# Four-stage sequence kernel: the attention norm's statistics moved to the first stage, fewer TensorE products in the second

## The chip, the cores and the metric

The kernel runs on one core of a Trainium2 chip. The metric is the device time of one execution in microseconds (us). Of several runs the median is taken.

## The reference, cut to what matters

The input is `x` of 16 sequences x 512 positions x 128 features. Four blocks follow one another. Each normalises its input over the features (mean and variance, no weights) and adds its result to `x`:

```python
x = x + mixer(layernorm(x))         # softplus(n@W1+b1) * n * sum((n@W2+b2)*(n@W3+b3))
x = x + ffn(layernorm(x))           # binarised weights, gelu, 128 -> 512 -> 128
x = x + attention(layernorm(x))     # 16 heads of 8; KV = k (outer) v; Y = q . cumsum(KV); Y @ projection
x = x + experts(layernorm(x))       # top 2 of 8 experts, 128 -> 512 -> 512 -> 128, gelu
```

`cumsum` runs over all 512 positions of a sequence. The experts work on all 8192 rows, each sent to two experts.

## The kernel before, in words

Everything is written by hand per engine: TensorE (PE), VectorE (DVE), ScalarE (ACT), GpSimd (POOL) and SyncE (SP) each have their own program, in the order in which it is written, and wait on semaphores. The 16 sequences stay in SBUF in `xres`, as 4 tiles of 128 positions each (`T = 4`). There are three stages.

**Stage one, mixer and FFN** (`mixer_ffn(i, u)` on each engine, some 33 to 199 us). Step `i` works on five sequences at once, each at another point of its way: `pipeline(engine, lead, tail, body, early)` writes the first `lead` steps out, loops over the middle ones in pairs, and writes the last ones out. In step `i` DVE does, in this order: `mixer_y` of sequence i-2 (lines 1424 and 1427, which need ACT's softplus), the normalised input `xn` of sequence i (`ln_apply` of stream 0, line 442), the statistics of sequence i+1 (stream 0) and of i-2 (stream 1) (line 400), `mixer_z` (1408), the small moment operations of both streams (408 to 426, with 1415 and 1419 in between), the FFN's result added to `xres` (1460), and `ln_apply` of stream 1 (442, into `xn2`). POOL does the mixer's residual add (`x_of(j)`, line 684), which stream 1's statistics need, and the power -1/2 of each variance (`ln_power`, line 435), one per stream and step, for which the `ln_apply` waits. PE's transposes (1022), mixer (1060) and FFN products (1069, 1075, 1080) follow, ACT copies, makes the softplus (843 to 850, with a table load at each end) and the gelus (837).

The moments are made from the 6 numbers that `bn_stats` leaves for a tile (count, mean and sum of squares of the even and of the odd elements), by six DVE instructions:

```python
dve.tensor_tensor(both[v], stats[v][:, :, 1:3], stats[v][:, :, 4:6], ALU.add)             # L408
dve.tensor_tensor(diff[v], stats[v][:, :, 1], stats[v][:, :, 4], ALU.subtract)            # L409
dve.tensor_scalar(nmean[:, v, :], both[v][:, :, 0], -0.5, None, ALU.mult)                 # L417
dve.tensor_scalar(var[:, v, :], both[v][:, :, 1], 1.0 / D, EPS, ALU.mult, ALU.add)        # L418
dve.scalar_tensor_tensor(diffsq[v], diff[v], 0.25, diff[v], ALU.mult, ALU.mult)           # L419
dve.tensor_tensor(veps[:, v, :], var[:, v, :], diffsq[v], ALU.add)                        # L426
```

**Stage two, attention and routing** (`attend_route(n, v)`, some 200 to 460 us). Step `n` does the attention of sequence i = n-1, prepares that of i+1, chooses the experts for sequence r = i-2, and sends the rows of sequence i-3 to their places in HBM. DVE's share, in order: statistics of r (line 400), the aggregation of the two norms (1555: `bn_aggr` for sequence i+1's attention norm and for r's), the masked states (1481), the one-hot choices, the products of q with the running sums (`query`, 1489) and their sums (`query_sum`, 1498), and between them the norms' polishing (1566 to 1580), the places (1534 to 1547), one outer product of k and v (523), the projection's add (1503), the statistics for sequence i+2's attention norm (400) and the top 8 (1510, 1516). `row_numbers` (1547) ends in `idx`, for which the row transfers wait. Once, in step 15, `choose_leader` (1586 on) stands ahead of it. PE makes the running sums over the positions as products with a triangle of ones (1161), `ranks` (1176: 14 small products per sequence), `transpose_y` (1129 and 1130: the intra-tile part of y brought to features x positions by a product with the identity, and the masked states' part, summed in PSUM), the projection (1138), q, k and v (1114), the scores (1168) and `states` (1149: k times v summed over earlier tiles). POOL makes three of the four outer products of a sequence (523) and issues eight indirect row transfers (711), in this order: outer products 1 and 2, six transfers, outer product 0 of the next sequence, two transfers:

```python
outer(i, u, 1); outer(i, u, 2)
scatter(i - 3, 1 - u, range(BEFORE_OUTER))
outer(i + 1, 1 - u, 0)
scatter(i - 3, 1 - u, range(BEFORE_OUTER, SCATTERS))
```

The inverse root for both norms of this stage comes from ACT (`seeds`: a logarithm, an exponential, and two scalings), polished by DVE, and ACT makes the normalised tiles (`normalise`, line 896).

**Stage three, the experts** (from some 463 us), is a long run of PE products on tiles of 256 rows; its first tiles stand interleaved with the end of stage two. The change does not touch it, except for the aggregation of the last two routing norms.

## Time and profile before

| | us |
|---|---|
| three runs | 1105.52, 1106.86 (median), 1108.99 |
| the profiled execution's own time | 1105.3 |
| its span, first to last instruction | 1103.7 |
| PE busy | 1042.5 (94%) |
| DVE busy | 856.2 (78%) |
| POOL busy | 564.4 (51%) |
| ACT busy | 557.1 (50%) |
| mean granted clock of PE | 0.978 of full |

"Busy" leaves out the issue of instructions and of transfers, so an engine can have no free time at less than 100%. A row of the timeline has the start, the duration, engine, line, operation, what it writes and reads, the number of merged instructions, and in brackets how long the engine stood idle before it and what ended that. Durations of neighbours overlap by their latency, so the price of an instruction is read from its start to the next one's start. A row of the chain has a start, the time until the next link, and the link.

### The profile page before, as it was taken

The page shows a single profiled execution, that of the slowest core. Times are in us where ns is not written, and L with a number is a line of the kernel's source. Part 1 is how long each engine was busy: PE and PEld are TensorE (multiplying, and loading weights), DVE is VectorE, ACT ScalarE, POOL GpSimd, SP SyncE. Part 2 cuts the span into 40 slices and gives each one's busy share as a digit, 9 for nine tenths or more (in the row PEclk, how much of TensorE's full clock was granted, in tenths as well). Part 3 has the DMA queues.
Part 4 walks back from the last instruction along what each step waited for, and adds up shares of the span by engine and source line. Part 5 has one row for each costly group of instructions (what it writes and reads, how often), then busy time and mean ns, then how long its engine had stood idle before and what let it go on. Part 6 is the DMA issues. An engine that isn't in the chain of part 4 may idle for free.

```text
span 1103.7 us, 25600 instructions
## 1 busy us (share of the span) xinstructions
PE 1042.5 (94%) x7495; PEld 903.5 (82%) x7495; DVE 856.2 (78%) x2777; ACT 557.1 (50%) x1263; POOL 564.4 (51%) x623
## 2 busy tenths in 40 slices
PE   2699999999999999889899999999999999999994
PEld 1477776666666666689899999999999999999994
DVE  5799996699999999967567686776776776776663
ACT  2488887445545545444344454454544444544442
POOL 3233332447888887756544545445445444444343
PEclk8699999999999999899999999999999999999998
DMA  5100000001111111434332433324233323322221
GB/s 154 42 1 0 0 1 0 1 20 49 42 56 53 39 53 51 122 75 94 89 47 40 93 54 48 84 41 91 48 51 74 49 50 73 52 30 30 30 29 15
DMA packets 76434, 54.43 MB, mean 49 GB/s; under 512 B 7925, under 2 KB 70601, under 8 KB 76361
## 3 DMA queue, kind: packets, MB, share of 16 engines
q0 software_dynamic: 26176, 26.89, 14.3%
q1 hardware_dynamic: 50184, 26.66, 8.9%
q8 instruction: 34, 0.56, 0.2%
q14 instruction: 40, 0.32, 0.1%
HBM read 26.90 MB, written 26.62 MB: 48 GB/s over the span
## 4 chain that ended last, share of the span: by engine, by line
PE 79%; DVE 8%; ACT 4%; issue 3%; POOL 3%; DMA 2%; DVEq 0%; POOLq 0%; ACTq 0%; SPq 0%
PE ps L1249 11%; PE ps L1251 11%; PE ps L1250 11%; PE ps L1161 9%; PE ps L1114 4%; PE ps L1069 3%; PE ps L1241 3%; PE ps L1274 3%; PE ps L1243 3%; PE ps L1242 3%; PE ps L1276 3%; PE ps L1275 3%; PE ps L1149 2%; PE ps L1022 2%; PE ps L1230 1%
## 5 line engine op out<-in xcount | busy, mean ns | idle before, releaser
L1249 PE MATMUL ps<-g1h,wh 128*128 128x256 f32 x1072 | 314.4, 293 | 3.0 <-ACT region L963 2.2
L1251 PE MATMUL ps<-g1h,wl 128*128 128x256 f32 x1072 | 302.5, 282 | 0.0
L1250 PE MATMUL ps<-g1l,wh 128*128 128x256 f32 x1072 | 302.1, 282 | 0.0
L758 POOL DMA_INDIRECT out_dram<-region,ids_cur x134 | 212.7, 1588 | 150.2 <-DVE region L1694 111.8
L1249 PEld LDWEIGHTS ps<-g1h,wh 128*128 128x128 f32 x1072 | 202.4, 189 | 4.5 <-issue 2.4
L1250 PEld LDWEIGHTS ps<-g1l,wh 128*128 128x128 f32 x1072 | 202.9, 189 | 0.0
L1251 PEld LDWEIGHTS ps<-g1h,wl 128*128 128x128 f32 x1072 | 202.3, 189 | 0.0
L711 POOL DMA_INDIRECT dispatched<-xrow,idx x128 | 131.4, 1026 | 50.5 <-issue 31.8
L968 ACT ACTIVATE region<-ps,ebias 128x256 f32<-128x256 f32 x67 | 31.9, 476 | 240.9 <-PE ps L1276 240.9
L957 ACT ACTIVATE region<-ps,ebias 128x256 f32<-128x256 f32 x268 | 113.0, 475 | 70.1 <-PE ps L1243 69.6
L1161 PE MATMUL ps<-region,tri 128*128 128x512 f32 x256 | 122.0, 599 | 2.0 <-DVE region L1489 1.5
L1681 DVE TENSOR_TENSOR g2l<-region,g2h 128x256 fp32r<-128x256 f32 x268 | 115.2, 430 | 9.2
L1681 DVE TENSOR_TENSOR g1l<-region,g1h 128x256 fp32r<-128x256 f32 x268 | 114.0, 426 | 9.3
L963 ACT ACTIVATE region<-ps,ebias 128x256 f32<-128x256 f32 x268 | 105.2, 474 | 15.7 <-PE ps L1251 15.0
L523 POOL TENSOR_TENSOR region<-region 128x1024 f32<-128x1024 f32 x48 | 93.1, 1957 | 36.8 <-ACT region L867 36.1
L1679 DVE CAST g2h<-region 128x256 fp32r<-128x256 f32 x268 | 83.0, 310 | 17.0 <-ACT region L963 15.7
L1489 DVE TENSOR_TENSOR region<-ps,region 128x512 f32<-128x512 f32 x128 | 85.7, 682 | 6.9 <-PE ps L1161 6.8
L1674 DVE TENSOR_TENSOR xl<-ps,xh 128x256 fp32r<-128x256 f32 x67 | 28.5, 425 | 70.7 <-ACT xh L950 70.7
L1679 DVE CAST g1h<-region 128x256 fp32r<-128x256 f32 x268 | 77.5, 289 | 5.4 <-PE ps L1251 3.7
L1694 DVE COPY region<-ps 128x256 f32<-128x256 f32 x67 | 28.4, 424 | 68.1 <-PE ps L1282 63.4
L749 POOL COPY ids_cur<-ids_mid 128x2 int32<-128x2 int32 x67 | 13.7, 204 | 129.8 <-DMA out_dram<-region,ids_cur 129.7
L435 POOL TENSOR_TENSOR rstd<-veps,neghalf 128x4 f32<-128x4 f32 x33 | 36.1, 1095 | 85.5 <-DVE veps L426 85.5
(213 smaller groups left out, 2382.1 us busy)
## 6 DMA issues: line engine op xcount, KB each, us to landing
region<-dispatched SPq DMA_DIRECT2D x67, 132.0 KB
wraw<-in_L_ffn_W_dram POOLq DMA_DIRECT2D x24, 256.0 KB, 4.0
dispatched<-padrow SPq DMA_DIRECT2D x36, 132.0 KB
xres<-in_L_attn_x_dram SPq DMA_DIRECT2D x16, 256.0 KB, 2.9
out_dram<-xres SPq DMA_DIRECT2D x16, 256.0 KB, 2.4
wraw<-in_L_ffn_W_dram POOLq DMA_DIRECT2D x6, 512.0 KB, 4.2
out_dram<-region,ids_cur POOLq DMA_INDIRECT x134, 3.4
dispatched<-xrow,idx POOLq DMA_INDIRECT x128, 2.4
```

Of the source, the lines that this page charges most:

```text
L523: return engine.tensor_tensor(kv[KV_OF[t]].rearrange("p (h e d) -> p h e d", e=HD, d=HD), k4.to_broadcast([P, NH, HD, HD]), v4.to_broadcas ...
L711: pool.indirect_dma_start(out=xdisp, out_offset=bass.IndirectOffsetOnAxis(ap=idx[u][:, k, t:t + 1], axis=0), in_=xrow[u][:, t, :], in_offs ...
L758: pool.indirect_dma_start(out=out, out_offset=bass.IndirectOffsetOnAxis(ap=ids_cur[:, s:s + 1], axis=0), in_=yout[:, s, :], in_offset=None ...
L957: act.activation(g1f[:, c, :], l1_ps[c % 2][:, :], ACT.Gelu, bias=ebias[p][:, c:c + 1])\
L963: act.activation(g2f[:, c, :], l2_of(g, c), ACT.Gelu, bias=ebias[p][:, EC + c:EC + c + 1])\
L1161: pe.matmul(cum_ps[half][:, :], tri[:, :], kv[KV_OF[t]][:, half * HALF:half * HALF + HALF], start=True, stop=True).then_inc(k_cum, 1)
L1249: pe.matmul(bank, wh[p][:, at2:at2 + P], g1h[:, k, :], start=(k == 0), stop=False)
L1250: pe.matmul(bank, wh[p][:, at2:at2 + P], g1l[:, k, :], start=False, stop=False)
L1251: last = pe.matmul(bank, wl[p][:, at2:at2 + P], g1h[:, k, :], start=False, stop=(k == EC - 1))
L1489: dve.tensor_tensor(prod[t % 2][:, half * HALF:half * HALF + HALF].rearrange("p (h e d) -> p h e d", e=HD, d=HD), cum_ps[half][:, :].rearr ...
L1679: dve.tensor_copy(gh[:, c, :], gf[:, c, :]).then_inc(hi, 1)
L1681: dve.tensor_tensor(gl[:, c, :], gf[:, c, :], gh[:, c, :].bitcast(F32), ALU.subtract).then_inc(lo, 1)
```

## The change

Six edits. (a) The attention norm's statistics of sequences 0 to 15 are made in stage one: DVE's step i makes them for sequence i-4 just after its FFN add, POOL raises them to the power at the head of step i+1, DVE makes the shift there and keeps both for all sequences in `rstdk` and `shiftk`. (b) Stage two loses this norm's statistics, its half of the aggregation, and its part in ACT's seeds; ACT's `normalise` reads the kept values. (c) In stage one, four `bn_aggr` and one add take the place of the six moment instructions of each stream. (d) DVE's stage-one order: the statistics of stream 0 and `mixer_z` move ahead of `ln_apply` of stream 0, whose place was right behind `mixer_y`. (e) `transpose_y` uses PE's transpose mode for the intra part, first, and adds the states' part after it. (f) `states` takes three wide products for six, `ranks` five for fourteen. The loops of DVE and POOL write out six steps ahead and five behind.

```diff
+            pool.memset(notyet[:, :], -1.0)
...
-        def ln_halves(dve, *norms):
...
+        def ln_moments_of(dve, v, n):
+            wait_apart(dve, consts, (ln_stats[v], n + 1), *([(ln_done[v], n)] if not isinstance(n, int) or n else []))
+            for t in range(T):
+                last = dve.bn_aggr(aggr[:, v, t, :], stats[v][:, t, :])
+            last.then_inc(ln_moments[v], 1)
+
+        def ln_variance(dve, v, n):
+            dve.wait_ge(ln_moments[v], n + 1)
+            dve.tensor_scalar(veps[:, v, :], aggr[:, v, :, 1], EPS, None, ALU.add).then_inc(ln_veps[v], 1)
...
+            def attention_power(m, u):
+                pool.wait_ge(k_veps, m + 1)
+                pool.tensor_tensor(rstdk[:, rows(m * T, T)], vepsk[u][:, :], neghalf[:, 0, :], ALU.pow)\
+                    .then_inc(k_rstd, 1)
             def mixer_ffn(i, u):
                 j = i - 2
+                if live(i - 5):
+                    attention_power(i - 5, 1 - u)
                 if live(j):
                     wait_apart(pool, consts, (a_y, j + 1))
...
-            pipeline(pool, 4, 2, mixer_ffn, early=2)
+            pipeline(pool, 6, 5, mixer_ffn, early=2)
...
-            def normalise(step, v, n, x, dst, *free):
+            def normalise(i, dst):
-                wait_apart(act, consts, (ln_shift, step), (xT_done[v], n - 1), *free)
+                wait_apart(act, consts, (k_shift, B), (xT_done[0], B + i - 1))
...
                 for t in range(T):
                     o = yT_ps[:, t * P:t * P + P]
+                    last = pe.matmul(o, yat[u][:, t, :], ident[:, :], start=True, stop=(t == 0), is_transpose=True)
                     if t > 0:
-                        pe.matmul(o, smask[u][:, t - 1, :], qT[u][:, t * P:t * P + P], start=True, stop=False)
-                    last = pe.matmul(o, yat[u][:, t, :], ident[:, :], start=(t == 0), stop=True)
+                        last = pe.matmul(o, smask[u][:, t - 1, :], qT[u][:, t * P:t * P + P], start=False, stop=True)
...
-                for t in range(1, T):
-                    for s in range(t):
-                        last = pe.matmul(sy_ps[:, (t - 1) * D:t * D], qkv[u][:, s, D:2 * D], qkv[u][:, s, 2 * D:3 * D],
-                                         start=(s == 0), stop=(s == t - 1))
+                for s in range(T - 1):
+                    last = pe.matmul(sy_ps[:, s * D:3 * D], qkv[u][:, s, D:2 * D],
+                                     qkv[u][:, s, 2 * D:3 * D].unsqueeze(1).to_broadcast([P, T - 1 - s, D]),
+                                     start=(s == 0), stop=(s == T - 2))
...
-                for t in range(T + 1):
-                    for s in range(min(t + 1, T)):
-                        last = pe.matmul(rank_ps[:, t * NE:t * NE + NE], (before if s == t else ones_bf)[:, :],
-                                         chosen[u][:, s, :], start=(s == 0), stop=(s == min(t, T - 1)))
+                for s in range(T):
+                    pe.matmul(rank_ps[:, s * NE:(T + 1) * NE], ones_bf[:, :],
+                              chosen[u][:, s, :].unsqueeze(1).to_broadcast([P, T + 1 - s, NE]), start=(s == 0), stop=False)
+                pe.matmul(rank_ps[:, 0:T * NE], notyet[:, :], chosen[u][:, :, :], start=False, stop=True)\
+                    .then_inc(r_rank, 1)
...
+            def attention_statistics(m, u):
+                wait_apart(dve, consts, (f_x, m + 1))
+                for t in range(T):
+                    last = dve.bn_stats(statsk[:, t, :], x_of(m)[:, t, :])
+                last.then_inc(k_stats, 1)
+                wait_apart(dve, consts, (k_stats, m + 1))
+                for t in range(T):
+                    last = dve.bn_aggr(aggrk[u][:, t, :], statsk[:, t, :])
+                last.then_inc(k_aggr, 1)
+                dve.wait_ge(k_aggr, m + 1)
+                dve.tensor_scalar(vepsk[u][:, :], aggrk[u][:, :, 1], EPS, None, ALU.add).then_inc(k_veps, 1)
+
+            def attention_shift(m, u):
+                dve.wait_ge(k_rstd, m + 1)
+                dve.scalar_tensor_tensor(shiftk[:, rows(m * T, T)], rstdk[:, rows(m * T, T)], -1.0,
+                                         aggrk[u][:, :, 0], ALU.mult, ALU.mult).then_inc(k_shift, 1)
...
                 if live(i - 2):
                     mixer_y(i - 2, u)
+                if normed(i + 1):
+                    ln_statistics(dve, 0, i + 1, x_normed(i + 1),
+                                  loaded(i + 1, 1 - u) if live(i + 1) else (f_x, 1))
+                if live(i - 1):
+                    mixer_z(i - 1, 1 - u)
                 if normed(i):
                     after(dve, a_y, i - 1)
                     ln_apply(dve, 0, i, x_normed(i), xn[u], 2)
...
                 if normed(i + 1):
-                    ln_variance(dve, (0, i + 1))
+                    ln_variance(dve, 0, i + 1)
+                if live(i - 4):
+                    attention_statistics(i - 4, u)
+                if live(i - 5):
+                    attention_shift(i - 5, 1 - u)
...
-                norms = (live(i + 1) or live(r)) and not opens(n)
                 if live(r):
                     ln_statistics(dve, 1, B + r, x_of(r), (k_x, r + 1))
-                if norms:
-                    aggregate(*[(v, B + k) for v, k in ((0, i + 1), (1, r)) if live(k)])
+                    aggregate(r)
...
-                if live(i + 2):
-                    ln_statistics(dve, 0, B + i + 2, x_of(i + 2), (f_x, B))
```

## Rows read from the trace of the kernel before

**Rows 1.** Busy time per engine by stretch: span, PE, PEld, DVE, ACT, POOL, clock, DMA.

```profile
54.90:181.40 126.50, 124.17 (x736) 91.83 (x735) 118.58 (x484) 107.65 (x144) 44.35 (x38) 1.00 0.00 0
...
252.70:431.20 178.50, 178.50 (x1013) 119.08 (x1012) 173.66 (x582) 89.32 (x233) 154.36 (x121) 1.00 0.15 50
...
458.00:465.00 7.00, 6.59 (x43) 6.16 (x44) 6.01 (x30) 3.51 (x9) 4.89 (x8) 0.56 0.17 47
```

**Rows 2.** DVE's timeline: a step of stage one, and the start of an early one.

```profile
103.56 0.69 DVE L1424 SCALAR_TENSOR_TENSOR region<-region 128x512 f32<-128x512 f32 x1
...
105.45 2.09 DVE L442 TENSOR_SCALAR xn<-xres,nmean,rstd 128x128 f32 x4
107.47 1.63 DVE L400 BATCH_NORM_STATS2 stats<-xres 128x6 f32 x8
109.02 0.86 DVE L1408 TENSOR_TENSOR region<-ps,bcat 128x320 f32<-128x320 f32 x2
109.81 0.15 DVE L408 TENSOR_TENSOR both<-stats 128x8 f32<-128x8 f32 x1
...
111.79 1.12 DVE L442 TENSOR_SCALAR region<-xres,nmean,rstd 128x128 f32 x4
112.82 0.16 DVE L426 TENSOR_TENSOR veps<-var,diffsq 128x4 f32<-128x4 f32 x1
113.47 0.69 DVE L1424 SCALAR_TENSOR_TENSOR region<-region 128x512 f32<-128x512 f32 x1 [0.49 <-ACT region L850]
...
54.90 0.69 DVE L1424 SCALAR_TENSOR_TENSOR region<-region 128x512 f32<-128x512 f32 x1 [3.14 <-ACT region L850]
```

**Rows 3.** POOL's timeline in the same steps.

```profile
105.68 1.26 POOL L684 TENSOR_TENSOR xres<-xres,region 128x512 f32 x1 [0.58 <-DVE region L1427]
...
113.05 1.01 POOL L435 TENSOR_TENSOR rstd<-veps,neghalf 128x4 f32<-128x4 f32 x1 [1.38 <-DVE veps L426]
```

**Rows 4.** DVE's timeline where one norm is aggregated alone, at the end of stage two.

```profile
459.96 0.87 DVE L400 BATCH_NORM_STATS2 stats<-xres 128x6 f32<-128x128 f32 x4
460.93 0.38 DVE L1555 BATCH_NORM_AGGREGATE aggr<-stats 128x2 f32<-128x6 f32 x4
461.35 0.17 DVE L1747 TENSOR_SCALAR veps<-aggr 128x4 f32<-128x4 f32 x1
```

**Rows 5.** The chain late in stage one: PE's FFN products, one step apart.

```profile
163.63 1.78 PE ps L1069 x4
...
173.16 1.78 PE ps L1069 x4
```

**Rows 6.** POOL's groups over ten steps of stage two (264.79 to 427.29 us).

```profile
L711 POOL DMA_INDIRECT dispatched<-xrow,idx x80 | 82.2, 1028 | 21.6 <-issue 17.0 <-ACT region L867 3.0 <-PE ps L1161 1.5
...
L523 POOL TENSOR_TENSOR region<-region 128x1024 f32<-128x1024 f32 x31 | 60.2, 1960 | 0.5
```

**Rows 7.** The chain through one step of stage two.

```profile
391.28 1.54 PE ps L1149 x12
...
393.25 1.72 PE ps L1161 x4
394.97 0.33 PE ps L1176 x14
...
395.86 0.22 PE ps L1130 x2
...
396.97 1.88 PE ps L1161 x4
```

**Rows 8.** The timeline at the step of `choose_leader`: POOL's two products, DVE's first instruction.

```profile
427.29 3.86 POOL L523 TENSOR_TENSOR region<-region 128x1024 f32<-128x1024 f32 x2
...
430.10 1.08 DVE L1586 TENSOR_TENSOR seen<-carry,ecap 128x8 f32<-128x8 f32 x1
```

**Rows 9.** POOL's timeline between the stages.

```profile
200.22 5.77 POOL L523 TENSOR_TENSOR region<-region 128x1024 f32<-128x1024 f32 x3 [12.61 <-ACT region L867]
```

**Rows 10.** The chain at the end of stage two.

```profile
459.52 0.43 PE ps L1130 x2
```

More of the change, by code:

```diff
@@ L653, in _ @@
                                pattern=[[1, P]], channel_multiplier=-1)
-            pool.affine_select(out=before[:, :], in_=ones_bf[:, :], compare_op=ALU.is_gt, fill=0.0, base=0,
-                               pattern=[[1, P]], channel_multiplier=-1)
+            pool.affine_select(out=notyet[:, :], in_=notyet[:, :], compare_op=ALU.is_ge, fill=0.0, base=0,
+                               pattern=[[-1, P]], channel_multiplier=1)
             pool.affine_select(out=blockmask[:, :, :], in_=blockmask[:, :, :], compare_op=ALU.is_ge, fill=0.0,
@@ L903, in normalise_rows @@
                 act.activation(xrow[u][:, :, D].bitcast(I32), ids[:, rows(r * T, T)], ACT.Copy)
-                normalise(step, 1, B + r, x_of(r), xrow[u])
+                wait_apart(act, consts, (ln_shift, r + 1), (xT_done[1], B + r - 1))
+                for t in range(T):
+                    last = act.activation(xrow[u][:, t, 0:D], x_of(r)[:, t, :], ACT.Identity, bias=shift[:, t:t + 1],
+                                          scale=rstdr[:, t:t + 1])
+                last.then_inc(ln_done[1], 1)
             def attend_route(n, v):
@@ L908, in attend_route @@
                 r = i - 2
-                if (live(i + 1) or live(r)) and not opens(n):
-                    seeds(n, i + 1, r)
+                if live(r):
+                    seeds(n, r)
                 if live(r) and not live(i):
-                    normalise_rows(n, r, u)
+                    normalise_rows(r, u)
                 if live(i - 1):
```

176 lines of the change are left out of this document (73 added, 103 removed).

## The prediction

> **What bounds the kernel now.** I read the stretches first, then the chain of waits for each, then the timelines where it changes engine. The change touches the first 463 us only; the experts behind them are left as they are.
>
> *Stage one.* From 54.9 to 181.4 us lie 13 steps, 126.50 us or 9.73 each, with DVE busy 118.6 of them [rows 1]. A step of DVE starts with `mixer_y` (103.56) and the next one starts at 113.47, after only 0.49 us of waiting for ACT; the reader is to see that DVE has hardly a free moment [rows 2]. Two instructions of one form differ: four normalised tiles take 1.12 us for stream 1, but 2.09 for stream 0 [rows 2]. The slow ones start at 105.45, and POOL's residual add runs from 105.68 for 1.26 us [rows 3]: DVE stands still beside it. PE's products are 9.53 us apart late in the stage [rows 5], so PE, too, has only 0.2 us to spare.
>
> *Stage two.* The chain runs through PE almost alone, which suggests that each product saved is time saved. POOL speaks against it. In ten steps of 16.25 us (162.5 us), its 80 row transfers take 82.2 us and 21.6 us of issue gap (the engine names beside that gap are of its usual 0.3 us, not of waits), and its outer products some 58.8 (30 of the 31 that the row counts): 162.6 in all [rows 6]. POOL has no free time there. The join is visible in the chain: the running sum of a first tile takes 1.72 us, the one behind POOL's outer product 1.88 [rows 7]; the 0.16 is PE waiting for POOL. PE alone would need 16.1, POOL needs 16.25.
>
> **The change part by part.**
>
> *The loop of stage one.* I add up DVE's new step from starts of one instruction to starts of the next. `mixer_y` 1.89, statistics of stream 0 0.78 (half of 107.47 to 109.02), `mixer_z` 0.79, `ln_apply` of stream 0 1.03, as stream 1's runs from 111.79 to 112.82 [rows 2]. The 1.0 us stall goes: POOL's add starts some 0.2 us after `mixer_y` and takes 1.26, and DVE meanwhile does 1.57 us of statistics and `mixer_z`. Then statistics of stream 1 0.78. From their end to the start of `ln_apply` of stream 1 the path is: aggregation and add, 1.39 from statistics to `veps` less the 0.78 [rows 4], so 0.61; hand-over to POOL 0.23 (112.82 to 113.05), the power 1.01 [rows 2, 3], and 0.1 back (an estimate, half of the hand-over). That is 1.95; before, 109.81 to 111.79, it was 1.98 [rows 2]. The six moment instructions were hidden by the power of the other stream, so that replacing them saves nothing on this path: DVE now waits some 0.3 us for POOL where it worked. `ln_apply` 1.03 and `veps` 0.1. New at the end: the attention norm, 1.39 to its `veps` [rows 4], the add and the shift 0.1 each: 1.59. The sum is 9.95; call it 9.9, since a wait's tail overlaps what follows. Against 9.73, 13 steps cost +2.2 us.
>
> What this rests on: the other engines must fit into 9.9. PE's 9.53 do. The path from `ln_apply` of stream 1 over PE and ACT to the next `mixer_y` is started about 1.0 us earlier in the step (7.2 us after its start; now 111.79 less 103.56, 8.2), so ACT's lateness of 0.49 goes [rows 2]. The normalised tile of stream 0 comes 4.5 us after the step's start instead of 3.9; PE takes it in order behind its FFN products, so I cost that at nothing while PE has 0.4 us to spare. Bounds: 9.53 from below (PE), 10.9 from above (the stall stays). POOL has one power more, 1.01 to 1.4, in a step in which it is busy for 3.4 of 9.73 [rows 1]; I cost it at nothing because DVE needs its result a step later. Queued behind it on POOL stands the residual add, for which DVE's statistics of stream 1 wait: that is the cover which could fail (rival three).
>
> *The early steps.* Before 54.9 us the attention norm is not yet due, and DVE waits 3.14 us for ACT [rows 2], so the path counts: the stall of 1.0 goes, the rest of the order is worth 0.1 the other way. -0.9, between -1.2 and 0.
>
> *The start and the join.* One more memset ahead of everything: +0.15. After the last FFN add DVE needs 1.39 for the last attention norm, POOL 1.01 for its power plus the hand-overs, and only then do POOL's first outer products begin, which now start at 200.22 [rows 9]: they move by some 2.2 us. Before, the second sequence's norm (statistics, seeds, polish) made PE wait at the same place; that wait goes. The one takes the other's place: +0.1, between -0.8 and +1.5.
>
> *Stage two until POOL is full.* POOL's transfers begin with the first `idx`, at 252.7 [rows 1]. Up to there PE and DVE decide. PE saves two records of 0.11 in each of four transposes' places, half of a pair of 0.22, so 0.44 a step; 14 rank products take 0.33 and five should take some 0.13 (an estimate in proportion); `states` streams as many columns as before, and its 1.54 [rows 7] include a wait for ACT, so I take 0.05 (0 to 0.3). DVE saves 0.78 of statistics and 0.3 of aggregation. Three steps lie ahead of the first `idx`, in the first of which there is nothing to transpose: -0.44 twice, and DVE's part of the last: -1.4 (-0.4 to -2.5).
>
> *Stage two while POOL is full.* Eleven steps (178.5 us by 16.25): the saved PE and DVE time becomes waiting for POOL's outer products, 0.16 growing to about 0.9 us a step. Taken as 0; its other bound is rival one. In the step of `choose_leader` POOL does wait for DVE, but DVE's first instruction there (430.10, 1.08 us for 8 numbers) is itself held until POOL's products, begun at 427.29, end at 431.15 [rows 8]. If DVE comes 0.5 us earlier it is held 0.5 longer: 0.
>
> *The end of stage two.* The last `transpose_y` lies on the chain at the lower clock, 0.43 a pair [rows 10], granted clock 0.56 there [rows 1]. Four halves of pairs go: -0.86; ACT's copy and the projection follow it at once. I take -0.8 (0 to -0.9).
>
> *The sum:* +0.15 - 0.9 + 2.2 + 0.1 - 1.4 + 0 - 0.8 = -0.65, about -0.7 us. The profiled execution took 1105.3 (span 1103.7 and 1.6 around it), so 1104.6; the median of the runs, 1106.86, is 1.6 above that execution, so 1106.2 as a median. I say 1106.1. About 0.3%, 3.3 us, can be told from no change.
>
> **A rule weighed against a row.** POOL's power at 113.05 runs for 1.01 us, and `mixer_y` starts at 113.47 in its middle with its usual 0.69 [rows 2, 3]: no stall. The Trainium skill, page "SBUF — State Buffer", section "Who interferes with whom", says that a VectorE instruction with two SBUF inputs contends with a GpSimd instruction that reads SBUF, and the later one is blocked until the earlier ends. By that rule the new power would hold `mixer_y` by up to its own length; the 1.08 us of [rows 8] agrees with the rule, the row of the power does not.
>
> **The rivals.**
>
> *One: POOL's issue gaps give way.* If POOL only kept step with PE, stage two would shorten by PE's saving, 0.44 + 0.2 + 0.05, about 0.7, in those 11 steps: -7.7, so 1098.4. For it: the chain names PE all the way. Against: POOL's row shows no wait of any size [rows 6], and 0.16 goes from PE to POOL [rows 7].
>
> *Two: the loop of stage one comes down to PE.* If DVE's small instructions overlap better than I added up, the loop sits at 9.53: 13 x 0.37 is -4.8, so 1101.3. For it: the sum has 0.3 of DVE waiting for POOL in it, which part of the added work could fill. Against: the written order puts the attention norm behind that wait.
>
> *Three: POOL's second power falls on `mixer_y` (slower).* In the new step the power is ready about when `mixer_y` starts, with POOL's residual add behind it and stream 0's `ln_apply` right behind that. If the two block one another, or the add slips until it meets `ln_apply` again, up to 1.0 us a step comes back: +13, so 1119. It decides from 10.2 us a step on (0.3 x 13 eats what is left of the gain and 3.3 us). For it: the 1.0 us that DVE stands beside POOL's add now, and a margin of only 0.1 us between the add's end and `ln_apply`. Against: the undelayed `mixer_y` at 113.47, and some 0.4 us between the power's end (begun with the step, 1.4 long at most) and `mixer_y`'s at 1.89, behind which the add starts.
>
> *Four: the clock.* PE waits longer in each step of stage two. Where it had waited for DVE, from 458 us on, it was granted 0.56 [rows 1], the lower level. A whole step at that level costs 16 us more: 1122. Against: a clock of 1.00 through stage two [rows 1].
>
> **How the numbers follow.** Forecast 0.48; one 0.13, two 0.16, three 0.18, four 0.05. The forecast's own range, by its bounds, is 1102 to 1110. Faster by over 0.3%: all of one, 0.13 of two, 0.04 of the forecast, 0.30. Within: 0.41 of the forecast, 0.03 of two, 0.02 of three, 0.46. Slower: 0.16 of three, four, 0.03 of the forecast, 0.24. The range is 1098 to 1113: it takes in rivals one and two and the lower half of three, and leaves out the rest of three and four, some 0.15.
>
> **What would show it.** In DVE's timeline of stage one: `ln_apply` of stream 0 at 1.1 instead of 2.1 us, steps of 9.9 us, no wait for ACT ahead of `mixer_y`, 0.3 us for POOL ahead of `ln_apply` of stream 1. In stage two: POOL's step still 16.25, PE waiting about 0.9 us for POOL ahead of the second running sum, the first transfer 1.4 us closer to the stage's start. The forecast is wrong if the steps of stage two shorten, or if those of stage one leave 9.7 to 10.1.

## The result, and the profile after

The changed kernel takes 1111.80 us (median of ten runs, 1110.13 to 1113.78); the kernel before, in ten runs beside it, 1105.37. The ratio is 1.0056, 95% interval 1.0043 to 1.0069: slower by about 6 us, small but clear of the noise, where -0.7 us was forecast. The profiled execution has a span of 1109.7 us against 1103.7.

The sum was cut at places that both kernels have, so it can be read place by place:

| stretch | before | after | difference | forecast |
|---|---|---|---|---|
| start to the first `mixer_y` | 33.14 | 36.59 | +3.45 | +0.15 |
| first to third `mixer_y` | 21.76 | 20.71 | -1.05 | -0.9 |
| 13 steps of stage one | 126.54 | 130.08 | +3.54 | +2.2 |
| last `mixer_y` to last `f_x` | 17.49 | 17.35 | -0.14 | 0 |
| last `f_x` to first transfer | 53.76 | 53.04 | -0.72 | -1.3 |
| 11 steps, POOL full | 180.94 | 180.85 | -0.09 | 0 |
| from there to the last `project` | 27.86 | 27.38 | -0.48 | -0.8 |
| `project` to the end | 642.2 | 643.7 | +1.5 | 0 |

The profiles lie 6.0 us apart where -0.65 was forecast. Two terms carry most of that miss of 6.7 us: the start, off by 3.3 us, and the loop, off by 1.3. Another 1.5 stand behind `project`. That stretch, and the one from the first to the third `mixer_y`, differ by 2 to 3 us between two profiles of one kernel, so these two differences are not certain (see the experiments).

The stretches of the changed kernel, answering to [rows 1] (span, PE, PEld, DVE, ACT, POOL, clock, DMA):

```profile
57.30:187.38 130.08, 126.26 (x741) 91.68 (x740) 122.50 (x588) 109.61 (x145) 57.74 (x51) 1.00 0.00 0
257.77:436.25 178.48, 170.72 (x799) 106.77 (x799) 165.67 (x495) 90.14 (x233) 154.27 (x121) 1.00 0.16 50
466.00:471.00 5.00, 5.00 (x22) 4.72 (x23) 4.52 (x18) 1.42 (x3) 3.44 (x4) 0.51 0.32 89
```

PE works 8 us less in stage two, DVE too, and the stretch is as long as before. The last row begins with `project`, at the lower clock.

**The start.** DVE's timeline, first the kernel before, then the changed one (the last row of each begins DVE's set-up of the binarised weights):

```profile
11.82 1.12 DVE L442 TENSOR_SCALAR xn<-xres,nmean,rstd 128x128 f32<-128x128 f32 x4 [1.13 <-POOL rstd L435]
14.11 0.87 DVE L400 BATCH_NORM_STATS2 stats<-xres 128x6 f32<-128x128 f32 x4 [1.18 <-DMA xres<-in_L_attn_x_dram]
...
20.16 0.17 DVE L1349 TENSOR_SCALAR nalpha<-absum 128x4 f32<-128x4 f32 x1 [3.19 <-ACT region L830]
```

```profile
14.05 0.87 DVE L407 BATCH_NORM_STATS2 stats<-xres 128x6 f32<-128x128 f32 x4 [4.11 <-DMA xres<-in_L_attn_x_dram]
14.84 0.87 DVE L1407 TENSOR_TENSOR region<-ps,bcat 128x320 f32<-128x320 f32 x2
15.62 1.11 DVE L431 TENSOR_SCALAR xn<-xres,aggr,rstd 128x128 f32<-128x128 f32 x4
...
23.61 0.17 DVE L1348 TENSOR_SCALAR nalpha<-absum 128x4 f32<-128x4 f32 x1 [6.00 <-ACT region L827]
```

The load of the third sequence lands at 14.1 us in both. Before, `xn` of the second sequence was written at 11.82, ahead of that wait; now the statistics of the third sequence stand in front of it, so `xn` waits for a load that it does not need, 3.8 us. ACT has the copy of its transpose ahead of its part of the set-up, and DVE's set-up waits for that part: 3.45 later at 23.61, and still 3.45 later at the first `mixer_y`.

**A step of stage one**, DVE's timeline, answering to [rows 2]:

```profile
97.69 0.69 DVE L1423 SCALAR_TENSOR_TENSOR region<-region 128x512 f32<-128x512 f32 x1 [0.49 <-issue]
...
101.04 1.11 DVE L431 TENSOR_SCALAR xn<-xres,aggr,rstd 128x128 f32 x4
102.06 0.86 DVE L407 BATCH_NORM_STATS2 stats<-xres 128x6 f32 x4
...
104.80 1.12 DVE L431 TENSOR_SCALAR region<-xres,aggr,rstd 128x128 f32 x4
105.83 0.17 DVE L420 TENSOR_SCALAR veps<-aggr 128x4 f32<-128x4 f32 x1
105.90 0.87 DVE L1433 BATCH_NORM_STATS2 statsk<-xres 128x6 f32 x4
...
107.56 0.69 DVE L1423 SCALAR_TENSOR_TENSOR region<-region 128x512 f32<-128x512 f32 x1
...
117.90 0.69 DVE L1423 SCALAR_TENSOR_TENSOR region<-region 128x512 f32<-128x512 f32 x1 [0.46 <-issue]
```

`xn` takes 1.11 us in place of 2.09, as forecast; from the second statistics to the second `ln_apply` lie 2.74 us (forecast 0.78 + 1.95), and the attention norm with `veps` takes 1.73 (forecast 1.59 and 0.1). One step is 9.87 us, the next 10.34: ahead of every second `mixer_y` in the loop stands a gap that no engine ends ("issue").

**POOL in stage two**, its groups from 269.70 to 432.20 us, answering to [rows 6]:

```profile
L708 POOL DMA_INDIRECT dispatched<-xrow,idx x81 | 83.2, 1027 | 21.9 <-issue 17.3 <-ACT region L864 3.0 <-PE ps L1160 1.5
L512 POOL TENSOR_TENSOR region<-region 128x1024 f32<-128x1024 f32 x30 | 58.2, 1957 | 0.5
```

Nothing moved: ten steps, 162.5 us, as before. What PE saves becomes a wait for POOL, in PE's timeline of one step:

```profile
304.34 1.98 PE L1160 MATMUL ps<-region,tri 128*128 128x512 f32 x4 [0.67 <-POOL region L512]
```

**The join**, POOL's timeline (the last `f_x` of DVE starts at 204.73), answering to [rows 9]:

```profile
207.16 1.01 POOL L672 TENSOR_TENSOR rstdk<-vepsk,neghalf 128x4 f32<-128x4 f32 x1 [2.78 <-DVE vepsk L1440]
208.14 5.76 POOL L512 TENSOR_TENSOR region<-region 128x1024 f32<-128x1024 f32 x3
```

POOL's first outer product starts 3.41 us after the last `f_x`, before 1.29 (200.22 less 198.93), since the last attention power stands in front of it.

**The end of stage two**, the chain, answering to [rows 10] (L991 is a table load of ACT, L872 its copy behind `transpose_y`):

```profile
464.05 1.28 ACT L991
465.35 0.61 ACT region L872
466.00 2.07 PE ps L1137 x8
```

ACT's copy now stands right behind the table load. In the kernel before, ACT's timeline had the same load, and only 0.50 us of waiting for PE between it and the copy:

```profile
459.05 1.28 ACT L992 ACT_TABLE_LOAD   x1
460.83 0.60 ACT L875 ACTIVATE region<-ps 128x512 f32<-128x512 f32 x1 [0.50 <-PE ps L1130]
```

So `transpose_y` could give no more than about 0.5 us there.

### The profile page after: what moved, and what is told of

It reads as the page before. It is cut to its first block, busy times and chain, and to the rows that moved or that the text cites. A ratio compares the mean times of both kernels' runs of the same rounds, so it can differ in the third digit from the quotient of the medians.

```text
span 1109.7 us, 25014 instructions
## 1 busy us (share of the span) xinstructions
PE 1032.9 (93%) x7191; PEld 886.3 (80%) x7191; DVE 850.4 (77%) x2776; ACT 558.3 (50%) x1255; POOL 584.6 (53%) x640
## 4 chain that ended last, share of the span: by engine, by line
PE 63%; POOL 9%; issue 5%; DVE 2%; DMA 2%; ACT 1%; POOLq 0%; SPq 0%; ACTq 0%; DVEq 0%
PE ps L1248 11%; PE ps L1250 11%; PE ps L1249 11%; PE ps L1160 6%; POOL dispatched L708 4%; POOL region L512 3%; PE ps L1240 3%; PE ps L1242 3%; PE ps L1241 3%; PE ps L1273 3%; PE ps L1275 3%; PE ps L1274 3%; PE ps L1113 2%; DMA out_dram<-region,ids_cur 1%; PE ps L1229 1%
## 5 line engine op out<-in xcount | busy, mean ns | idle before, releaser
L962 ACT ACTIVATE region<-ps,ebias 128x256 f32<-128x256 f32 x268 | 105.5, 475 | 15.0 <-PE ps L1250 14.1
L512 POOL TENSOR_TENSOR region<-region 128x1024 f32<-128x1024 f32 x48 | 93.0, 1956 | 21.8 <-ACT region L864 20.8
L1160 PEld LDWEIGHTS ps<-region,tri 128*128 128x128 f32 x256 | 44.5, 190 | 50.7 <-issue 32.3
```

Source lines behind the costliest of these rows:

```text
L512: return engine.tensor_tensor(kv[KV_OF[t]].rearrange("p (h e d) -> p h e d", e=HD, d=HD), k4.to_broadcast([P, NH, HD, HD]), v4.to_broadcas ...
L962: act.activation(g2f[:, c, :], l2_of(g, c), ACT.Gelu, bias=ebias[p][:, EC + c:EC + c + 1])\
L1160: pe.matmul(cum_ps[half][:, :], tri[:, :], kv[KV_OF[t]][:, half * HALF:half * HALF + HALF], start=True, stop=True).then_inc(k_cum, 1)
```

## The experiments

All seventeen profiles (with the repeats below) cut at the same places, in us; ratios against the kernel before, with their 95% intervals:

| kernel | ratio | first `mixer_y` | step of stage one | join | 11 steps | `project` to end |
|---|---|---|---|---|---|---|
| before | 1 | 33.14 | 9.73 | 53.76 | 180.9 | 642.2 |
| changed | 1.0056 (1.0043 to 1.0069) | 36.59 | 10.01 | 53.04 | 180.9 | 643.7 |
| e1 first steps | 1.0015 (1.0003 to 1.0027) | 33.23 | 10.01 | 53.04 | 180.8 | 643.5 |
| e2 old products | 1.0047 (1.0029 to 1.0065) | 36.40 | 10.01 | 54.29 | 181.0 | 641.0 |
| e3 norm back | 0.9956 (0.9940 to 0.9972) | 33.26 | 9.51 | 52.79 | 181.1 | 643.7 |
| e4 order alone | 0.9959 (0.9946 to 0.9973) | 33.01 | 9.51 | 53.71 | 181.2 | 641.3 |
| e5 written out | 0.9996 (0.9986 to 1.0006) | 33.27 | 9.75 | 53.05 | 181.1 | 644.0 |
| e6 half outer | 1.0030 (1.0017 to 1.0043) | 33.27 | 10.01 | 53.65 | 179.2 | 643.6 |
| e7 power later | 1.0033 (1.0020 to 1.0046) | 33.24 | 10.01 | 52.26 | 180.9 | 647.6 |
| e8 opening products | 0.9962 (0.9946 to 0.9977) | 33.12 | 9.51 | 52.82 | 181.0 | 643.7 |
| e9 POOL more | 1.0151 (1.0126 to 1.0175) | 33.26 | 10.00 | 53.04 | 195.7 | 644.1 |
| e10 = e4 again | one run, 1100.4 us | 33.12 | 9.51 | 53.72 | 181.0 | 640.7 |
| e11 = e2 again | one run, 1115.4 us | 36.48 | 10.01 | 54.29 | 181.2 | 644.3 |
| e12 = e8 again | one run, 1101.7 us | 33.12 | 9.51 | 52.80 | 181.0 | 643.5 |
| e13 before, written out | 0.9998 (0.9988 to 1.0008) | 33.13 | 9.64 | 53.62 | 181.0 | 643.2 |
| e14 order, written out | 0.9967 (0.9956 to 0.9979) | 33.13 | 9.51 | 53.61 | 181.0 | 641.3 |
| e15 freed | 0.9993 (0.9981 to 1.0004) | 33.20 | 9.75 | 52.26 | 180.8 | 647.2 |

The first four columns of times repeat within 0.4 us in kernels that agree there. The last does not: e2 and e11 are one kernel, 641.0 and 644.3. Nor does a stretch that the table leaves out, from the first to the third `mixer_y`. Both profiles with the old order take 21.7 to 21.8 us there, ten of the fifteen with the new one 20.6 to 21.2, and the other five 18.9 to 19.0. PE's first eight FFN products make this difference, here in the changed kernel and in e5:

```profile
47.11 5.68 PE L1068 MATMUL ps<-xnT,bw1T 128*128 128x512 f32 x8 [0.69 <-ACT xnT L820]
43.77 3.98 PE L1068 MATMUL ps<-xnT,bw1T 128*128 128x512 f32 x8 [0.69 <-ACT xnT L820]
```

In the kernel before they take 6.16 us. The recorded clock tells only part of it: 0.50 up to 48 us in the kernel before, but 1.00 in the changed kernel and in e5 alike.

**e1, the first steps.**

```diff
+                opening = isinstance(i, int) and i < 2
+                if opening:
+                    after(dve, a_y, i - 1)
+                    ln_apply(dve, 0, i, x_normed(i), xn[u], 2)
                 if normed(i + 1):
                     ln_statistics(dve, 0, i + 1, x_normed(i + 1),
...
-                if normed(i):
+                if normed(i) and not opening:
```

> The changed kernel with one thing put back: in steps 0 and 1 alone VectorE writes xn ahead of the statistics of the next sequence, as before. Theory (the order edit made VectorE wait for the load of x[2] ahead of xn): the first mixer_y starts at 33.1 to 33.4 us in place of 36.6, the step of the loop stays 10.0, the join and stage two stay, so about 1108.4 us, 1.003 of the kernel before. Rival (the later start is the six written-out steps' code, or the statistics of the wider pipeline): the first mixer_y stays at 36.6 and the ratio at 1.0055.

The theory holds: the first `mixer_y` is back at 33.23, 3.4 us earlier, loop, join and stage two stay, and some 4 of the 6 us are gone from the total.

**e2, the old products.** `transpose_y`, `states` and `ranks` as before.

```diff
-                    last = pe.matmul(o, yat[u][:, t, :], ident[:, :], start=True, stop=(t == 0), is_transpose=True)
                     if t > 0:
-                        last = pe.matmul(o, smask[u][:, t - 1, :], qT[u][:, t * P:t * P + P], start=False, stop=True)
+                        pe.matmul(o, smask[u][:, t - 1, :], qT[u][:, t * P:t * P + P], start=True, stop=False)
+                    last = pe.matmul(o, yat[u][:, t, :], ident[:, :], start=(t == 0), stop=True)
...
```

> The changed kernel with TensorE's products as before (states, ranks and the transposed intra part; only TensorE's edits are undone). Theory (POOL sets the step of stage two, TensorE's saving only becomes idle time): the step between two first scatters stays 16.25, and only the join and the tail lose, about 0.4 us each: 1112 to 1113.5 us, 1.006 to 1.008 of the kernel before. Rival (TensorE sets the step, and without these edits the change would cost more): the step grows by what the products cost, to about 16.9, over 11 steps 7 us: about 1119 us, 1.012.

TensorE's saving is worth nothing in the 11 steps: 181.0 with the old products. It is worth 1.25 us in the join. In the total it cannot be seen: the interval overlaps that of the changed kernel, and the median lies 1 us lower, not higher; the same kernel's single run as e11 took 1115.4 us, above all six of e2 (1109.7 to 1112.8).

**e3, the norm back in stage two, and e4, the order alone.** e3 keeps the order (as e1 has it), the aggregated moments and the fewer products; e4 keeps the order only. The edit of e4 on the kernel before:

```diff
                 if live(i - 2):
                     mixer_y(i - 2, u)
-                if normed(i):
+                opening = isinstance(i, int) and i < 2
+                if opening:
                     after(dve, a_y, i - 1)
                     ln_apply(dve, 0, i, x_normed(i), xn[u], 2)
-
                 if normed(i + 1):
                     ln_statistics(dve, 0, i + 1, x_normed(i + 1),
                                   loaded(i + 1, 1 - u) if live(i + 1) else (f_x, 1))
+                if live(i - 1):
+                    mixer_z(i - 1, 1 - u)
+                if normed(i) and not opening:
+                    after(dve, a_y, i - 1)
+                    ln_apply(dve, 0, i, x_normed(i), xn[u], 2)
                 if live(i - 2):
                     ln_statistics(dve, 1, i - 2, x_of(i - 2), (a_x, i - 1))
-                if live(i - 1):
-                    mixer_z(i - 1, 1 - u)
                 if live(i - 2):
                     ln_halves(dve, (1, i - 2))
```

> The changed kernel without its first part: the attention's input norm is made in stage two again, by the code of before; kept are the order in the mixer's steps (with xn first in steps 0 and 1), the aggregated moments and the fewer products. Theory (the statistics moved into the first stage are what makes its loop slower; the order and the aggregates gain): the loop's step falls from 9.73 to 9.5 to 9.6, 13 steps 2 to 3 us, the steps ahead of it 1 us less, the start as before, the tail 0.5 us less, stage two at 16.25 a step: about 1100.5 us, 0.9955 of the kernel before. Rival (the order or the aggregates are what slows the loop): the step stays at 9.9 or above, 1106 us or more, ratio 1.001 or above.

> The kernel before with one edit of the change: VectorE's order in the mixer's steps (statistics and mixer_z ahead of xn, the second statistics behind it), with xn first in steps 0 and 1. Theory (xn's 2.09 us were 1 us of contention with POOL's addition, and the order takes it away): xn's group takes 1.1 us, the loop's step falls from 9.73 to about 9.55, the steps ahead of it gain 1 us, about 1102 us, 0.997 of the kernel before. Rival (the contention goes to the next instruction, or what it frees is lost waiting for POOL's addition): the step stays at 9.7, ratio 1.000.

Both theories hold, the total of each within 1 us. DVE's timeline in e4:

```profile
101.39 0.69 DVE L1424 SCALAR_TENSOR_TENSOR region<-region 128x512 f32<-128x512 f32 x1 [1.08 <-ACT region L850]
...
104.74 1.11 DVE L442 TENSOR_SCALAR xn<-xres,nmean,rstd 128x128 f32 x4
...
110.92 0.69 DVE L1424 SCALAR_TENSOR_TENSOR region<-region 128x512 f32<-128x512 f32 x1 [1.07 <-ACT region L850]
```

`xn` takes 1.11, and DVE now waits 1.07 us for ACT in every step, where before a gap of 0.49 stood in every second one. The step is 9.51, close to the 9.53 at which PE's products stood apart [rows 5]. The order is thus the whole gain, and e3, with the aggregates and the fewer products on top, is no faster: 1101.5 against 1101.1 us. e3 against e1 prices the norm moved into stage one: 0.50 us in each of 13 steps, 6.5 us (e5 and e14 will show that about half of this is the loop's jump, which the fuller step no longer hides).

**e5, the loop written out,** on e1.

```diff
-            pipeline(dve, 6, 5, mixer_ffn, early=2)
+            for i in range(B + 5):
+                mixer_ffn(i, i % 2)
```

> The changed kernel with xn first in steps 0 and 1, and with VectorE's loop over the mixer's steps written out in full (the same instructions in the same order, no loop). Theory (with the added statistics VectorE's own instructions fill the whole step, and the 0.46 to 0.49 us without a releaser ahead of every second mixer_y are its jump back to the head of the loop, which nothing covers any more): those gaps go, the 13 steps fall from 10.01 to about 9.86 each, 2 us in all, about 1105.9 us, 1.000 of the kernel before. Rival (the gap is a wait for ScalarE or POOL that the profile does not show, or fetching the longer code costs the same): the steps stay at 10.0, 1107.8 us, ratio 1.0015.

```profile
101.29 0.69 DVE L1423 SCALAR_TENSOR_TENSOR region<-region 128x512 f32<-128x512 f32 x1
...
108.40 1.12 DVE L431 TENSOR_SCALAR region<-xres,aggr,rstd 128x128 f32<-128x128 f32 x4 [0.19 <-POOL rstd L424]
...
111.03 0.68 DVE L1423 SCALAR_TENSOR_TENSOR region<-region 128x512 f32<-128x512 f32 x1
```

In DVE's timeline the gaps are gone, and the steps are 9.75: 3.3 us in all, where 2 were expected. So the gap is the jump, with whatever the loop does at it. The three gaps ahead of `mixer_y` and one of 0.35 in the loop's first step make 1.8 us; the rest is spread over the steps (9.87 without a gap, now 9.75), and which part of the loop's own instructions that is, the profile does not show.

**e13 and e14, the same edit in the kernel before and in e4** (there `range(B + 4)`), to see whether the 0.49 us of [rows 2] was the jump too.

> The kernel before with VectorE's loop over the mixer's steps written out in full, nothing else. Theory (the 0.49 us ahead of every second mixer_y, which the profile lays to ScalarE, are VectorE's jump back, and VectorE's own work sets the loop there too): the gaps go, the step falls from 9.73 to 9.53 or so (TensorE's pace, 5 gaps of 0.49 less what TensorE then holds back), 2 us in all, ratio 0.998. Rival (VectorE waits there for ScalarE, as the profile says): the gaps stay, the step stays 9.73, ratio 1.000.

> The kernel of the order alone with VectorE's loop over the mixer's steps written out in full. Theory (in that kernel VectorE waits in each step, so the jump lies beside a wait and costs nothing): the step stays 9.505, total as with the loop, 1101 us, 0.996 of the kernel before. Rival (the jump lies on the path of that loop as well): the step falls to 9.3, 1098.5 us, 0.994.

```profile
102.95 0.70 DVE L1424 SCALAR_TENSOR_TENSOR region<-region 128x512 f32<-128x512 f32 x1
...
112.66 0.69 DVE L1424 SCALAR_TENSOR_TENSOR region<-region 128x512 f32<-128x512 f32 x1 [0.27 <-ACT region L850]
```

Both were partly right for the kernel before (the rows are e13's): written out, 0.27 of the 0.49 us stays, a real wait for ACT, and the step falls by 0.10, not 0.2. The profile had put the whole gap down to ACT. In e14, where DVE waits for ACT in each step, the jump costs nothing: 9.51 with the loop and without. Written out, the moved norm thus costs 0.24 us a step (e5's 9.75 less 9.51); the loop doubles that.

**e6 and e9, is POOL full?** Both stand on e1. e6 gives DVE one half of POOL's third outer product, e9 gives POOL a half product more, whose result nobody reads.

```diff
-                outer_product(pool, u, t).then_inc(k_outer, 1)
+                outer_product(pool, u, t, slice(0, NH // 2 if t == 2 else NH)).then_inc(k_outer, 1)
...
+                    dve.wait_ge(k_qkv_copied, 5 * i + 3)
+                    outer_product(dve, u, 2, slice(NH // 2, NH)).then_inc(k_outer_dve, 1)
                     query(i, u, 1, 0)
```

```diff
+                if t == 2:
+                    after(pool, k_more, i)
+                    pool.tensor_tensor(more[:, :].rearrange("p (h e d) -> p h e d", e=HD, d=HD),
...
+                                       .unsqueeze(3).to_broadcast([P, NH // 2, HD, HD]), ALU.mult).then_inc(k_more, 1)
                 outer_product(pool, u, t).then_inc(k_outer, 1)
```

> The changed kernel with xn first in steps 0 and 1, and with one half of POOL's third outer product of each sequence (512 of its 1024 columns) made by VectorE. Theory (POOL, with three outer products at 1.95 and eight scatters at 1.27, sets the 16.25 us of a step of stage two): POOL's step falls by 0.95, VectorE's work (15.1 of 16.25 busy) grows by 0.6 and ends next, so 15.6 to 15.9 a step, 4 to 7 us over 11 steps: 1101 to 1104 us, 0.996 to 0.998 of the kernel before. Rival (something else sets 16.25, or VectorE's half, which has two SBUF inputs, waits for POOL's outer product to end): the step stays at 16.25 or grows, 1107.8 us or more, ratio 1.0015 or above.

> The changed kernel with xn first in steps 0 and 1, and with one more half of an outer product (512 columns, into a tile that nobody reads) on POOL for each sequence. Theory (POOL is full in stage two): its 0.95 us come onto each of the 11 steps between the first scatter and the one behind choose_leader whole, 180.9 us become about 191, the total about 1122 us with the join and the end, 1.014 of the kernel before. Rival (POOL waits for others as they wait for it, and giving it less gained only 0.16 a step for that reason): the 180.9 us grow by under 4.

e9: the 11 steps grow by 14.8 us, 1.35 each, all of the added work and more. Its POOL timeline:

```profile
285.95 1.07 POOL L703 TENSOR_TENSOR more<-region 128x512 f32<-128x512 f32 x1
286.98 1.94 POOL L514 TENSOR_TENSOR region<-region 128x1024 f32<-128x1024 f32 x1
289.09 1.81 POOL L717 DMA_INDIRECT dispatched<-xrow,idx  x1 [0.17 <-issue]
```

The half product takes 1.03 to the next start; the first transfer behind the products takes 1.81 us in place of 1.01 in e1, and the second 0.96 in place of 1.42, 0.34 together. POOL is full. e6 shows how close the next limit lies: 1.7 us over the 11 steps, 0.15 each of the 0.95 that POOL was relieved of. POOL's timeline there:

```profile
280.80 2.98 POOL L513 TENSOR_TENSOR region<-region 128x1024 f32<-128x1024 f32 x2
285.38 1.01 POOL L709 DMA_INDIRECT dispatched<-xrow,idx  x1 [1.61 <-DVE idx L1571]
```

POOL now waits 1.61 us for DVE's `idx` in every second step; DVE is busy 173.5 of 178 us. Neither of the two expected values for e6 came in the 11 steps: less than the theory's 4 to 7 us, and not the rival's nothing. In the total nothing is gained: 1.0030 against 1.0015 for e1, with intervals that overlap; the join and the stretch behind the 11 steps are each 0.6 us longer than in e1.

**e7, the last power behind the first outer products,** on e1, DVE's last shift likewise.

```diff
-                if live(i - 5):
+                if live(i - 5) and not last_sequence(i - 5):
                     attention_power(i - 5, 1 - u)
...
                     outer(i, u, 2)
+                    if last_power(n):
+                        attention_power(B - 1, (B - 1) % 2)
...
-                wait_apart(act, consts, (k_shift, B), (xT_done[0], B + i - 1))
+                wait_apart(act, consts, (k_shift, i + 1), (xT_done[0], B + i - 1))
```

> The changed kernel with xn first in steps 0 and 1, and with the last sequence's attention power (POOL) and shift (VectorE) made behind the first sequence's outer products in place of ahead of them; ScalarE's normalising waits for its own sequence's shift in place of all sixteen. Theory (the statistics moved to stage one gave nothing in the join because POOL's first outer product stands behind that power, 3.4 us after the last f_x in place of 1.3): the first outer product starts 1.3 us after f_x again, the join from the last f_x to the first scatter falls from 53.04 to 51 to 51.5, total about 1106 us, 1.000 of the kernel before. Rival (the join is set by what comes behind, TensorE's products and transposes in its order): the join stays at 52.8 to 53.0, ratio 1.0015.

POOL's first outer products start 1.29 us after `f_x`, as expected, and the join falls to 52.26, 0.78 less and not 1.5 to 2. PE had waited for POOL only 0.52 us, ahead of the first running sum, in e1 (first row; `f_x` starts at 201.76); in e7 (second row; `f_x` at 199.61) PE's own queue (q, k and v, the states, a transpose) is next, and the sum starts 0.7 us sooner behind `f_x`:

```profile
207.17 3.96 PE L1160 MATMUL ps<-region,tri 128*128 128x512 f32 x8 [0.52 <-POOL region L512]
204.33 3.85 PE L1170 MATMUL ps<-region,tri 128*128 128x512 f32 x8
```

DVE pays a little for it: beside the outer product an add of four numbers a partition is held.

```profile
200.40 0.87 DVE L1443 BATCH_NORM_STATS2 statsk<-xres 128x6 f32<-128x128 f32 x4
201.38 0.38 DVE L1447 BATCH_NORM_AGGREGATE aggrk<-statsk 128x2 f32<-128x6 f32 x4
201.79 1.08 DVE L1450 TENSOR_SCALAR vepsk<-aggrk 128x4 f32<-128x4 f32 x1
```

The total did not follow: `project` to the end took 647.6 us.

**e8, the fewer products in the opening sequences only.** On e3: `states` and `transpose_y` choose between the new products and those of before, `ranks` is as before everywhere.

```diff
+                if isinstance(i, int) and i < 4:
+                    for s in range(T - 1):
+                        last = pe.matmul(sy_ps[:, s * D:3 * D], qkv[u][:, s, D:2 * D],
...
+                else:
+                    for t in range(1, T):
...
```

> The kernel of the norm put back (order with xn first in steps 0 and 1, aggregated moments, attention norm in stage two), with the fewer products for the states and the transposed intra part only in the four sequences that stand outside the loop at the start of stage two; the loop, the end and all ranks have the products of before. Theory (the fewer products gain in the join, and lose behind it: in the three profiles that have them the time from the last project to the end is 643.5 to 643.7, in the three that have the old ones 641.0 to 642.2): join 52.8, the time from the last project to the end 641 to 642, so about 1100 us, 0.995 of the kernel before. Rival (the longer end comes from the aggregates, or by chance): 643.5 from project to the end, 1101.5 us, 0.996.

The join is 52.82, the end 643.7: the join went as the theory has it, the end as the rival. **e10 to e12** are e4, e2 and e8 again, for second profiles of the end.

> The kernel of the order alone once more, for a second profile. Theory (the time from the last project to the end goes with the products of TensorE ahead of it): 641 us again, with project at 1.16 us. Rival (it goes with the clock that TensorE happens to have there, which is not the kernel's): another time, 642 to 644 with project at 2.07 us.

> The changed kernel with the products of before once more, for a second profile. Theory (the products set the end): 641 us from the last project to the end, project at 1.16 us, and the first mixer steps at 18.9 or 20.8 us, whichever level the clock has at 47 us. Rival (chance): 642 to 644 with project at 2.07 us.

> The kernel with the fewer products in the opening sequences only, once more, for a second profile. Theory (the products set the end, and its first profile was a chance): 641 us from the last project to the end. Rival (the aggregated moments and what stands in this kernel give 643.7 for good): 643.7 again, project at 2.07 us.

e10 gave 640.7, e11 644.3, e12 643.5. e11 had `project` at 1.16 us as e2 did, and yet 3.3 us more. So neither the products nor the time of `project` alone sets the end. All eight profiles with the fewer products there took 643.5 us or more, the nine with the old ones 640.7 to 644.3: that the fewer products lengthen the end is not shown, and not excluded.

**e15, the changed kernel freed of three losses** (e1, e5 and e7 together).

> The changed kernel freed of three losses: xn first in steps 0 and 1, VectorE's loop over the mixer's steps written out, the last attention power behind the first outer products. Theory (the parts add): first mixer_y at 33.25, the loop 9.75 a step, the join 52.26, so 0.8 us less than with the first two alone: about 1103.5 us, 0.999 of the kernel before, still above the kernel of the order alone by 2 us, since the norm's statistics in the loop cost 0.25 a step there. Rival (without the jump VectorE's earlier end finds something else in the join): no gain over the first two alone, 1.000.

Loop and join come as expected, 9.75 and 52.26, and the total is the same as e5's within the intervals: what the join gave is not seen in it. The end took 647.2 us, as in e7, but this profile is of the longest of e15's twelve runs (1107.84; their median is 1104.99), so that what the end takes in the others stays open. The stretch of 120 us that begins 15 us ahead of the last `project`, in e10, then in the changed kernel, then in e15:

```profile
442.93:562.93 120.00, 105.80 (x829) 98.70 (x829) 84.45 (x279) 53.19 (x133) 72.07 (x84) 0.97 0.34 81
```

```profile
451.00:571.00 120.00, 102.15 (x775) 95.10 (x774) 83.56 (x276) 51.83 (x129) 70.96 (x83) 0.96 0.34 85
```

```profile
443.72:563.72 120.00, 102.26 (x751) 95.59 (x749) 81.89 (x271) 50.43 (x125) 70.27 (x82) 0.93 0.34 81
```

The mean granted clock goes with the end at its extremes: 0.97 in e10, e2 and e4 (640.7 to 641.3 us), 0.93 in e15 and e7 (647.2 and 647.6). PE's timeline of e15 shows how a stretch at the lower clock begins:

```profile
472.69 0.28 PE L1252 MATMUL ps<-xh,wl 128*128 128x256 f32 x1
475.23 0.55 PE L1258 MATMUL ps<-g1h,wh 128*128 128x256 f32 x1 [2.26 <-ACT region L972]
475.57 0.41 PE L1259 MATMUL ps<-g1l,wh 128*128 128x256 f32 x1
```

Products of one form take 0.28 us ahead of a wait of 2.26 us for ACT, and 0.41 behind it, where the granted clock from 475.0 to 477.5 us is 0.52: the lower level (1.2 GHz in place of 2.4). But the clock is not all of it: eight profiles with 0.96 ended between 641.3 (e14) and 644.3 (e11). No run here steers these waits by themselves, so the cause of the +1.5 us at the end stays open; it lies within what one kernel gives twice.

## Why the prediction was wrong

**The step that failed first: "+0.15, the start".** The text costed edit (d) in the loop and in the early steps from 54.9 us back, and for the start itself only the memset. But the edit holds for steps 0 and 1 too, where what was moved ahead of `xn` waits for a load. The rows were there to be read: the wait of 1.18 us for the DMA, behind `xn`, in DVE's timeline before. It cost 3.45 us, and e1 takes 3.4 of them back. With this term the change is a loss and not a small gain. The measured 1111.80 us lies inside the stated range of 1098 to 1113, but outside the forecast's own 1102 to 1110: in the part held for rival three, which did not come. That is luck.

**The loop: the mechanism right, a row misread.** DVE's sum of 9.95, taken as 9.9, came out at 9.87, with each part within 0.11 us. What was wrong is "ACT's lateness of 0.49 goes": 0.22 of it went with the loop (e13), and what the loop costs stays, in a fuller step that hides none of it. With it the step is 10.01, so +3.5 in place of +2.2 us. Writing the loop out takes 3.3 us from the changed loop (e5) and 1.3 from the one before (e13): 2 of the 3.5 us are the loop's own, a term that the sum did not have, and 1.5 are the norm's cost less the order's gain.

**The early steps, -0.9, came to -1.05,** but with chance in it: at a like time of the first FFN products (6.0 to 6.2 us) the new order takes 21.0 to 21.2 us (e1, e4, e8, e11, e15) against 21.76, a gain of 0.6 to 0.7. **Stage two with POOL full, the step of `choose_leader` among it, forecast at 0, came to -0.09.** e9 bears the bound out; e6 adds that it lies only 0.15 us a step above the next one. The wait for POOL ahead of the second running sum, forecast at 0.9, is 0.67 in the row shown.

**The join, -1.3 in two terms, came to -0.72.** The products gave 1.25 there (e2), more than the two times 0.44. The norm taken out of stage two gave nothing: e3, which makes it there, has a join 0.25 shorter. The power ahead of POOL's first product, forecast to stand against the second sequence's norm at +0.1, costs 0.78 by e7.

**The end of stage two, -0.8, came to -0.48:** ACT's table load was next, 0.50 us away by the rows of before. And the stretch from `project` on, costed at nothing, came out 1.5 longer, for a cause that stays open.

**The rivals.** One (POOL's gaps give way) falls with 180.85 us. Two (9.53 a step) needs the norm out of the loop, as in e3. Three (the power falls on `mixer_y`) did not come: `mixer_y` starts and lasts as usual, and `xn` takes 1.11; the right sign, by another mechanism. Four (the clock) did not come in stage two, 1.00 throughout; behind it the clock of 0.51 answers to the 0.56 of [rows 1].

## What to carry to other kernels

An order that gains in the steady loop has to be read again for the first steps, where other transfers are still under way: there an instruction moved ahead may wait for a load, and everything behind it in the queue waits too. Where one engine is full, what is saved on the others buys nothing in that stretch; moved into a stage whose engine is nearly full, the freed work costs what does not fit into that engine's waits: here 0.50 us of its 1.7 us a step, half of it through a loop's jump that a wait had hidden. No kernel here is faster, beyond the intervals, than the smallest edit, the order alone with the first two steps left as they were: 0.9959 of the kernel before, and 0.9967 with the loop written out.

## What the runs showed of the hardware

- The jump back of VectorE's loop, with what the loop does at it, shows as 0.46 to 0.49 us of idle time where its own work fills the step, and costs nothing where it waits a microsecond in the step anyway (e5; e4 and e14). A profile may put part of that gap down to the engine whose semaphore comes next: in [rows 2], 0.22 of the 0.49 us (e13). The Trainium skill, page "Runtime: NRT & Kernel Launch", section "Instruction fetch mechanics", calls a taken branch out of the fetched pages a reason for a stall; no run here tells a fetch from the jump itself.
- An instruction of VectorE with a single tensor input was held beside a POOL outer product: four numbers a partition, 1.08 us in place of 0.17 (e7). The prediction weighed the rule for two SBUF inputs alone. The Trainium skill, page "SBUF — State Buffer", section "Who interferes with whom", also counts `tensor_scalar`, under conditions on its operands, among the operations that can take the ports VectorE shares with GpSimd, and the row agrees, as does `xn`'s 2.09 us beside POOL's add, which the order brought to 1.11.
- Single profiles of one kernel differ by 2 to 3 us in two places: e2 and e11 took 18.9 and 21.1 us from the first to the third `mixer_y` (PE's first eight FFN products 3.98 and 6.07 us), and 641.0 and 644.3 from `project` to the end.
